# Residual with a quantised, low-rank-corrected weight: the two low halves of the low-rank factors and a third slot for activation loads

## The edit

The low part bl of B gets 128 rows: ScalarE fills rows 64 to 127 with copies of a 64 by 64 block of the identity's lower right corner repeated along the columns, early in its program, and the matmul with bl takes all 128 rows of at. GpSimd makes the low part of A after the first two x_lo and no longer ahead of the first weight block. Activation loads rotate through three slots, the third in a quarter of the output buffer (osb, slot 1). On VectorE x_turn(7) goes ahead of w_lo(0, 1), and the evacuation of cell (0, 1) and the last x_turn go ahead of finish(1, .); the evacuations of cells (0, 1), (0, 2) and (0, 3) wait for the slots that they overwrite. On ScalarE the first mask of weight block 1 goes ahead of x_hi(7).

```diff
--- before.py
+++ after.py
@@ -41,6 +41,7 @@
     KH = KT // 2
     JB = 4
     PAIR = 2
+    XRING = 3
     BANK_D, BANK_W, BANK_C = 2, 6, 7
     HALVES = TH * 2
 
@@ -70,7 +71,7 @@
         xraw = sb("xraw", [P, 2, NA, I // NA])
         at = sb("at", [2 * R, I], F32R)
         bh = sb("bh", [2 * R, NJ, P], F32R)
-        bl = sb("bl", [R, NJ, P], F32R)
+        bl = sb("bl", [2 * R, NJ, P], F32R)
         ident = sb("ident", [P, P])
         logs = sb("logs", [P, NJ, G])
         scale = sb("scale", [P, NJ, G])
@@ -97,7 +98,7 @@
 
         s_log, s_code, s_a, s_b = sem("log_loaded"), sem("code_loaded"), sem("a_loaded"), sem("b_loaded")
         s_w = [sem(f"weight_loaded{n}") for n in range(2)]
-        s_x = [sem(f"x_loaded{n}") for n in range(2)]
+        s_x = [sem(f"x_loaded{n}") for n in range(XRING)]
         s_zero, s_const = sem("ident_zeroed"), sem("ident_ready")
         s_exp, s_thr = sem("exp_step"), sem("threshold_step")
         s_scale, s_s0, s_codes, s_nthr = sem("scales_ready"), sem("lowest_scaled"), sem("codes_scaled"), sem("thresholds_ready")
@@ -132,6 +133,11 @@
         def low_rank_term(j):
             return acc[:, BANK_D + 2 * (j % 2):BANK_D + 2 * (j % 2) + 2, :].rearrange("p n e -> p (n e)")
 
+        def x_slot(n):
+
+            return (xraw[:, n % XRING, :, :] if n % XRING < 2 else
+                    osb[:, 1, :, :].rearrange("p t e -> p (t e)").rearrange("p (t i) -> p t i", t=NA))
+
         def xT(n):
 
             return osb[:, 2 + n % 2, :, :].rearrange("p t e -> p (t e)")
@@ -164,10 +170,10 @@
                     sp.dma_start(un[Q * q:Q * (q + 1), j % 2, :], wt[j, q]).then_inc(s_w[j % 2], 16)
 
             def load_x(n):
-                if n >= 2:
-                    sp.wait_ge(s_xT, n - 1)
+                if n >= XRING:
+                    sp.wait_ge(s_xT, n - XRING + 1)
                 for a in range(NA):
-                    sp.dma_start(xraw[Q * a:Q * (a + 1), n % 2, :, :], xt[n, a]).then_inc(s_x[n % 2], 16)
+                    sp.dma_start(x_slot(n)[Q * a:Q * (a + 1), :, :], xt[n, a]).then_inc(s_x[n % XRING], 16)
 
             def store(j, c):
                 sp.wait_ge(s_evac, NC * j + c + 1)
@@ -219,7 +225,7 @@
                 for h in range(2):
                     bank, cols = BANK_D + 2 * (j % 2) + h, slice(N * h, N * (h + 1))
                     nc.tensor.matmul(acc[:, bank, :], bh[:, j, :], at[:, cols], start=True, stop=False)
-                    last = nc.tensor.matmul(acc[:, bank, :], bl[:, j, :], at[0:R, cols], start=False, stop=True)
+                    last = nc.tensor.matmul(acc[:, bank, :], bl[:, j, :], at[:, cols], start=False, stop=True)
                 last.then_inc(s_delta, 1)
 
             def turn_weight(j, h):
@@ -271,7 +277,7 @@
                     if c == 0 and j + 2 < NJ:
                         if j == 0:
                             pe.wait_ge(s_al, 1)
-                            pe.wait_ge(s_bl, 1)
+                            pe.wait_ge(s_bl, 2)
                         low_rank(j + 2)
 
         @block.scalar
@@ -325,6 +331,10 @@
             for n in range(NJ // JB):
                 nc.scalar.mul(bh[:, JB * n:JB * (n + 1), :], acc[:, n, :].rearrange("r (j p) -> r j p", j=JB),
                               LORA_ALPHA / R).then_inc(s_bh, 1)
+
+            act.wait_ge(s_const, 1)
+            nc.scalar.copy(bl[R:2 * R, :, :].rearrange("r j (n e) -> r (j n) e", e=R),
+                           ident[R:2 * R, 0:R].unsqueeze(1).to_broadcast([R, NJ * P // R, R])).then_inc(s_bl, 1)
             x_hi(0)
             act.wait_ge(s_nthr, 1)
             X_AT = {(0, 2): 1, (0, 4): 2, (0, 6): 3, (1, 4): 4, (1, 6): 5}
@@ -337,11 +347,9 @@
                         x_hi(X_AT[(h, k)])
             x_hi(6)
             w_hi(0, 1)
-            x_hi(7)
             for k in range(TH):
                 mask(1, k)
-                if k >= 1:
-                    x_hi(7 + k)
+                x_hi(7 + k)
             x_hi(NX - 2)
             x_hi(NX - 1)
             for j in range(1, NJ):
@@ -419,10 +427,10 @@
                 nc.vector.tensor_scalar(nthr[:, :], thr[:, :], -1.0, None, ALU.mult).then_inc(s_nthr, 1)
 
             def x_turn(n):
-                dve.wait_ge(s_x[n % 2], 16 * NA * (n // 2 + 1))
+                dve.wait_ge(s_x[n % XRING], 16 * NA * (n // XRING + 1))
                 if n >= 2:
                     dve.wait_ge(s_xl, n - 1)
-                nc.vector.transpose(xT(n), xraw[:, n % 2, :, :].rearrange("p t (k d) -> p k t d", d=Q)
+                nc.vector.transpose(xT(n), x_slot(n).rearrange("p t (k d) -> p k t d", d=Q)
                                     ).then_inc(s_xT, 1)
 
             def add_low_rank(j, h):
@@ -465,9 +473,13 @@
                 dve.wait_ge(s_main, n + 1)
                 if n == 0:
 
-                    dve.wait_ge(s_bl, 1)
-                if j == 0 and c == 2:
-                    dve.wait_ge(s_xl, NX)
+                    dve.wait_ge(s_bl, 2)
+                if n == 1:
+
+                    dve.wait_ge(s_xT, NX - 1)
+                if n >= 2 and n < NC:
+
+                    dve.wait_ge(s_xl, NX - 3 + n)
                 if j >= PAIR and j % PAIR == 0:
                     dve.wait_ge(s_out[c], 16 * NA * (j // PAIR))
                 e = j % PAIR
@@ -501,19 +513,18 @@
                         w_lo(0, 0)
                 finish(0, h)
             x_turn(6)
+            x_turn(7)
             w_lo(0, 1)
-            x_turn(7)
             for k in range(TH):
                 for h in range(2):
                     pick(1, k, h)
                 x_turn(8 + k)
                 if k == 3:
                     evacuate(0, 0)
-                if k == 5:
-                    evacuate(0, 1)
+            evacuate(0, 1)
+            x_turn(NX - 1)
             for h in range(2):
                 finish(1, h)
-            x_turn(NX - 1)
             evacuate(0, 2)
             EVAC_AT = {0: 0, 3: 1}
             for j in range(1, NJ):
@@ -571,24 +582,26 @@
                 nc.gpsimd.tensor_tensor(u, u, r, ALU.mult).then_inc(done, 1)
 
             pool.wait_ge(s_const, 1)
-            pool.wait_ge(s_ah, 1)
-            nc.gpsimd.tensor_tensor(at[R:2 * R, :], araw[R:2 * R, :], at[R:2 * R, :].bitcast(F32), ALU.subtract
-                                    ).then_inc(s_al, 1)
-            pool.wait_ge(s_al, 1)
             pool.wait_ge(s_s0, 2)
             pool.wait_ge(s_b2, 1)
             begin(0)
             normalise_first(0, s_n0)
             normalise_first(1, s_n)
-            for n in range(4):
+            for n in range(2):
+                x_lo(n)
+            pool.wait_ge(s_xl, 2)
+            pool.wait_ge(s_ah, 1)
+            nc.gpsimd.tensor_tensor(at[R:2 * R, :], araw[R:2 * R, :], at[R:2 * R, :].bitcast(F32), ALU.subtract
+                                    ).then_inc(s_al, 1)
+            pool.wait_ge(s_al, 1)
+            for n in range(2, 4):
                 x_lo(n)
             begin(1)
             pool.wait_ge(s_init, 2)
             pool.wait_ge(s_bh, NJ // JB)
             pool.wait_ge(s_delta, 2)
-            nc.gpsimd.tensor_tensor(bl[:, :, :], bfull[:, :, :], bh[0:R, :, :].bitcast(F32), ALU.subtract
-                                    ).then_inc(s_bl, 1)
-            pool.wait_ge(s_bl, 1)
+            nc.gpsimd.tensor_tensor(bl[0:R, :, :], bfull, bh[0:R, :, :].bitcast(F32), ALU.subtract).then_inc(s_bl, 1)
+            pool.wait_ge(s_bl, 2)
             x_lo(4)
             normalise(1)
             for n in range(5, NX):
```

## The program it belongs to

```python
lora_delta = lora_B @ lora_A * (32.0 / 64)
cb = codebook / jnp.clip(jnp.max(jnp.abs(codebook)), 1e-08)
scale = jnp.exp(scale_log)                       # one per row and group of 128 inputs
wg = (weight + lora_delta).reshape(O, I // 128, 128)
normalized = wg / scale
thresholds = (cb[:-1] + cb[1:]) * 0.5
idx = jnp.searchsorted(thresholds, normalized, side='left')
quantized = cb[idx]
w = quantized                                    # straight-through form of it
w_eff = (w * scale).reshape(O, I) + lora_delta
return x + x @ w_eff.T
```

## Where the time went without the edit

| | |
|---|---|
| time, median of 3 runs | 253.22 us (253.09 to 255.34) |
| the profiled execution's own time | 253.95 us |
| its span | 252.2 us |
| PE busy | 212.8 us (84%) |
| DVE, ACT, POOL busy | 152.8, 94.3, 66.8 us |
| mean granted TensorE clock | 0.958 |

### Profiler output for the unedited kernel

One profiled execution on the slowest core, in us unless ns is written; L12 is line 12 of the kernel. 1 busy time (PEld: TensorE's weight loads), 2 busy tenths in 40 slices (PEclk: granted clock), 3 DMA queues, 4 the chain that ended last, 5 costly groups with the idle time before them and its releaser, 6 DMA issues.

```text
span 252.2 us, 2537 instructions
## 1 busy us (share of the span) xinstructions
PE 212.8 (84%) x872; PEld 165.7 (66%) x872; DVE 152.8 (61%) x254; ACT 94.3 (37%) x103; POOL 66.8 (26%) x41
## 2 busy tenths in 40 slices
PE   0850375956669999999999999999999999999991
PEld 0410244645558788878887888788878888888880
DVE  1998985989633856485568547854775578621111
ACT  3458454776404620461066016602650364000000
POOL 1388859688671000300120031004000300000000
PEclk9999996895958999999999999999999999999999
DMA  6939436865600125362003253430033330001453
GB/s 140 228 108 232 91 86 174 231 179 165 167 0 1 24 59 111 79 146 83 0 3 75 53 115 83 93 83 0 4 83 83 83 83 3 0 0 28 101 122 84
DMA packets 47036, 21.96 MB, mean 87 GB/s; under 512 B 37680, under 2 KB 45872, under 8 KB 47024
## 3 DMA queue, kind: packets, MB, share of 16 engines
q1 hardware_dynamic: 45792, 21.77, 36.9%
q10 hardware_dynamic: 1232, 0.04, 0.3%
HBM read 13.41 MB, written 8.39 MB: 86 GB/s over the span
## 4 chain that ended last, share of the span: by engine, by line
PE 70%; DVE 12%; DMA 6%; issue 4%; ACT 2%; SPq 2%; POOL 1%; ACTq 1%; DVEq 0%
PE acc L249 22%; PE acc L251 21%; PE acc L250 21%; DMA xraw<-in_x_dram 5%; DVE osb L425 5%; PE acc L233 2%; DVE v L443 2%; SPq L170 2%; PE acc L222 2%; PE acc L221 1%; ACT xh L285 1%; DMA logs<-in_L_cond_scale_log_dram 1%; DVE thr L413 1%; POOL xl L564 1%; DVE v L450 1%
## 5 line engine op out<-in xcount | busy, mean ns | idle before, releaser
L249 PE MATMUL acc<-xh,wh 128*128 128x512 f32 x256 | 105.9, 414 | 14.0 <-POOL xl L564 9.1
L250 PE MATMUL acc<-xl,wh 128*128 128x512 f32 x256 | 103.4, 404 | 0.0
L251 PE MATMUL acc<-xh,wl 128*128 128x512 f32 x256 | 103.3, 404 | 0.0
L443 DVE COPY_PREDICATED v<-masks,acc 128x512 f32<-128x512 int32 x112 | 74.0, 720 | 4.0 <-ACT masks L303 2.2
L249 PEld LDWEIGHTS acc<-xh,wh 128*128 128x128 f32 x256 | 50.2, 196 | 26.6 <-issue 13.7
L303 ACT ACTIVATE masks<-un,nthr 128x1024 f32<-128x1024 f32 x49 | 55.7, 1151 | 24.7 <-DVE v L443 23.7
L474 DVE STREAM_TRANSPOSE osb<-acc 128x512 f32<-128x512 f32 x32 | 22.9, 715 | 64.0 <-PE acc L251 60.4
L251 PEld LDWEIGHTS acc<-xh,wl 128*128 128x128 f32 x256 | 50.3, 197 | 11.1
L250 PEld LDWEIGHTS acc<-xl,wh 128*128 128x128 f32 x256 | 50.4, 197 | 10.0
L558 POOL TENSOR_TENSOR un<-un,rscale 128x1024 f32<-128x1024 f32 x7 | 13.3, 1897 | 109.0 <-DVE un L433 109.0
L564 POOL TENSOR_TENSOR xl<-osb,xh 128x1024 fp32r<-128x1024 f32 x16 | 37.8, 2373 | 11.3 <-ACT xh L285 11.3
(11 more groups left out here) (49 smaller groups left out, 48.1 us busy)
## 6 DMA issues: line engine op xcount, KB each, us to landing
xraw<-in_x_dram SPq DMA_DIRECT2D x64, 128.0 KB, 3.1
out_dram<-osb SPq DMA_DIRECT2D x64, 128.0 KB, 2.5
un<-in_L_cond_weight_dram SPq DMA_DIRECT2D x32, 128.0 KB, 3.4
un<-in_L_cond_lora_A_dram SPq DMA_DIRECT2D x2, 256.0 KB, 4.1
v<-in_L_cond_lora_B_dram SPq DMA_DIRECT2D x4, 64.0 KB, 2.6
logs<-in_L_cond_scale_log_dram ACTq DMA_DIRECT2D x4, 8.0 KB, 2.7
cb<-in_condB_codebook_dram ACTq DMA_DIRECT2D x1, 4.0 KB, 2.8
```

What stands on the lines that cost most here:

```text
L249: nc.tensor.matmul(acc[:, n % 2, :], wh[:, j % 2, k, :], xh[:, k, toks], start=k == 0, stop=False)
L250: nc.tensor.matmul(acc[:, n % 2, :], wh[:, j % 2, k, :], xl[:, k, toks], start=False, stop=False)
L251: last = nc.tensor.matmul(acc[:, n % 2, :], wl[:, j % 2, k, :], xh[:, k, toks], start=False, stop=k == KT - 1)
L443: nc.vector.copy_predicated(v_half(j, h), m.bitcast(I32), codes[:, k + 1, j, :, h].unsqueeze(2).unsqueeze(3) .to_broadcast([P, NA, KH, Q]) ...
```

## Timing with the edit

Faster: a run takes 4.0% less time than it did.

The changed kernel took 244.87 us (241.72 to 245.08) beside 254.18 us (253.09 to 255.34) for the kernel before: a ratio of 0.960, 95% interval 0.951 to 0.970. The forecast was 245.7 us with a range of 243.0 to 249.5.

The account below looks back on a forecast made before the run. From cell (0, 3) on TensorE works almost without a gap, so its start and the matmuls behind it count. 253.2 - 4.0 (padding) - 3.5 (earlier last low part of x) = 245.7 us, range 243.0 to 249.5.

Parts of the forecast that it names:

- The price of the 64-row matmul: TensorE's low-rank terms: switching between 64 and 128 rows costs 0.8 us each; padding five of six gives 4.0 us.
- An earlier start of cell (0, 3): Ahead of cell (0, 3): the last low part of x was estimated to come 3.5 us earlier.
- Slot and order: From 40 to 70 us: third slot and new order remove waits between transposes; VectorE then needs about 2.6 us per block.
- The low part of A later: Before cell (0, 3): frees VectorE of a 2.32 us operation, but other waits leave little of it by 30 us.
- The way to the other side: Strongest counter-case: late weight load, 4.0 us, and identity addition's wait, 2.3 us, less padding's 4.0, give 255.5 us; slower 0.02.
- the late load of weight block 1: On SyncE's queue: it holds the activation loads behind it by about 4 us.
- VectorE's addition of the identity: On VectorE: it waits behind a GpSimd subtraction, 2.3 us, as the threshold step did.

## Review

### Why the prediction was right, and which of its terms was too small

The main cause of the outcome is two things of like size. The padding of the low part of B takes row-count changes out of TensorE's saturated stretch, which is worth some 4 us: with the padding alone the kernel went from 253.38 to 249.72 us. The third slot together with the new order of VectorE and ScalarE starts that stretch, the one from cell (0, 3) to the end, some 5 us earlier: at 66.78 and 66.02 us in two traces and not at 71.44. The whole change brought 244.87 us beside 254.18, and on another chip 243.22 beside 253.76.

That the forecast of 245.7 us lies within 1 us of the first of these is in part luck. It was reckoned from 253.2 us and foresaw a fall of 7.5; the falls measured were 9.3 and 10.5 us. The direction and the mechanisms were right, the size of the earlier start was too small, the clock's share was left out, and the higher time of the kernel before in that comparison (254.18) hid some of it. The 243.22 us lie just inside the lower end of the range, 243.0.

**The price of the 64-row matmul: right, cause and size.** The prediction took the 0.8 us that a low-rank term cost above five plain starts (1.94 us against 1.14) as the price of switching between 64 and 128 rows, and counted five of six terms, 4.0 us. After the change the five starts take 1.14 us. With the padding alone the time fell by 3.7 us. With the 64-row matmuls kept but put side by side, two switches in place of four, the five starts took 1.54 us: 0.20 us for each switch. The time fell by 1.2 us there (0.7 to 2.2). The Trainium skill says under TensorEngine Tiling (Array Packing), Key Properties, that changing the tiling mode drains TensorE. These traces agree in this: the cost follows the number of changes between 128*128 and 64*128 (0.80 us for four, 0.40 for two) and not that of 64-row matmuls. That the price is the time of a drain no run shows.

**An earlier start of cell (0, 3): right in direction, too small.** The prediction gave the earlier last low part of x, and with it the earlier start, 3.5 us. Cell (0, 3) started at 71.44 us before the change, and at 66.78 and 66.02 us in two traces of the changed kernel, 4.7 and 5.4 us earlier. The estimate reckoned a pace of 2.6 us for a block; measured from block 8 to 14 it was 2.5 us (15.2 us for six), which over seven blocks would be some 0.5 us of the 1.2 to 1.9 that were missed. The prediction does not work the 3.5 us out, so where the rest was lost stays open. GpSimd's idle time ahead of its low parts of x fell from 11.3 to 4.0 us, and from 46.69 to 66.64 us, where it made the last eight of them, it was busy for 19.05 of 19.95 us: there GpSimd, and no longer VectorE, is close to setting the pace. The two traces of the changed kernel differ by 0.8 us at that start, and 0.6 of it was there from VectorE's first addition on (13.61 and 12.97 us).

**Slot and order: I had added what works only together.** The prediction gave one figure for the third slot and the new order and did not part them. With two slots in the new order the kernel took 250.19 us; with three slots in the old order 249.23 us; with the padding alone, which has neither, 249.72 us; with both 243.22 us. Either part alone gives nothing that these runs resolve, both together 6 to 7 us. The starts of cell (0, 3) say the same: 72.73 us with two slots in the new order, 70.70 with three in the old, 71.80 with the padding alone, and 66.78 and 66.02 with both; the clock, told below, gives the rest of what both together bring. Which of the moves in the new order counts was not run apart. With two slots VectorE waits for loads, most at three of the blocks (2.0, 2.2 and 1.7 us). With three slots in the old order the last transpose stands behind the finish of weight block 1 (where the low-rank term and the identity are added), the identity's addition in it takes 2.28 us beside a GpSimd subtraction, and block 8 was already 1.7 us later: the last transpose starts at 65.83 us and not at 61.10, and GpSimd idles for 3.06 us ahead of the last low part. I had expected 2 to 3 us of gain from the slot in the old order and missed the stall.

**The low part of A later: worth nothing, as forecast.** It does remove a stall of VectorE: beside that subtraction on GpSimd a one-element-per-row operation took 2.32 us, its neighbours 0.15 us. But VectorE then waited for the first low-rank term on TensorE (1.46 us), and the load of weight block 1, which waits for the low part of A, was issued at 24.25 and not at 19.03 us, so VectorE waited 0.71 us for it. Cell (0, 0) started at 30.60 us before the change and at 31.02 and 30.24 in the two traces after it, so nothing was gained by then. With the low part of A made first again the kernel took 243.25 us, level with the 243.22 without.

**The way to the other side.** The prediction's strongest counter-case was the late load of weight block 1 holding the activation loads by 4 us, and VectorE's addition of the identity waiting 2.3 us for GpSimd. The first did not happen: in the changed kernel the transposes of blocks 4 to 15 waited for no load. The second exists, 2.28 us with the slot in the old order, but in the changed kernel the last transpose goes ahead of the finish, and the addition took 0.71 us, off the path to cell (0, 3). The Trainium skill, SBUF — State Buffer, under "SBUF: two separate sides", says that a VectorE operation with two SBUF inputs and a GpSimd operation that reads SBUF exclude each other for a whole instruction. The traces agree: the VectorE operations that stood still (2.32, 2.33 and 2.28 us, each beside one GpSimd subtraction) read two operands from SBUF. An addition on VectorE that takes one of its operands from PSUM took 0.65 us in the changed kernel (from 62.27 us), wholly beside GpSimd's subtractions (61.15 to 65.87 us), and 0.65 us too in the kernel before, where GpSimd stood idle (at 65.07 us).

**A small term that was not counted: the clock.** The stretch behind the start of cell (0, 3) shrank by 4.44 us in the first trace of the changed kernel and by 5.38 us (180.76 to 175.38) in the second. Four of these are the low-rank terms; the prediction put the rest at nothing. TensorE started cell (0, 3) at half its clock (1.2 in place of 2.4 GHz) in all three, but stayed there for different times:

```profile
71.44:77.20 5.76, 5.76 (x15) 4.49 (x16) 2.44 (x4) 0.00 (x0) 2.73 (x2) 0.50 0.00 0
77.20:78.00 0.80, 0.80 (x6) 0.71 (x5) 0.00 (x0) 0.34 (x1) 0.31 (x1) 0.89 0.00 0
```

```profile
66.00:69.00 3.00, 2.98 (x7) 2.42 (x8) 0.65 (x2) 0.00 (x0) 2.71 (x2) 0.50 0.02 5
69.00:70.00 1.00, 1.00 (x5) 0.80 (x5) 0.00 (x0) 0.00 (x0) 0.00 (x0) 0.97 0.00 0
```

The first pair are windows of the kernel before, the second of the changed kernel's second trace; the granted clock is the third figure from the end. At the lower level the matmuls start 0.43 us apart, at the upper one 0.23, so a stretch at the lower level costs about half its length. With 0.89 for its second window the kernel before stayed there until about 77.4 us, 5.9 us in all, against 3.0 us in the second trace of the changed kernel. Half the difference, 1.4 us, is time: 4.0 + 1.4 = 5.4 us, beside 5.38 measured. In its first trace the changed kernel stayed at the lower level until about 71.7 us, 5.0 us in all, worth 0.5 us, and 4.0 + 0.5 = 4.5 us is near the 4.44 measured. Why the clock rose sooner in one run than in the other is open. The change need not have to do with it: the mean granted clock of 13 runs of the kernel before lay between 0.955 and 0.963.

### What to carry to other kernels

Where a short matmul of fewer rows stands in a saturated stream of full ones, read the starts of its neighbours: the price lies at the changes of row count (0.20 us each here), and padding the operand to full rows removes it; where that can't be had, put the short ones side by side. A deeper load ring paid here only once the consumer's order let the earlier data through (249.23 us without that order, 243.22 with it), so look, before adding one, for what each engine does just ahead of the last block of the phase. An engine's stall is worth its length only if nothing else held that engine at the same place: here 2.3 us of VectorE were worth nothing at 9 us, and stood on the path at 63 us.

### What the runs showed of the hardware that I had not expected

The same kernel's TensorE came back from half the clock after 3.0 us of cell (0, 3) in one trace and after 5.0 us in another, which is 1 us of time, without any change of its instructions.
